# Layer 1 window attention on TensorE: padded heads and values, eight score tiles at once, and the value bias folded into the output bias

### Which function is being tuned?

```python
DIM, HEADS, HD, HALF = 128, 8, 16, 32

def _sliding_window_attn(q, k, v):          # [B, H, S, HD]
    scale = Dh ** (-0.5)
    for o in range(-HALF, HALF + 1):
        s = einsum('bhsd,bhsd->bhs', q, roll(k, -o, axis=2)) * scale
        scores.append(where((pos + o >= 0) & (pos + o < S), s, -inf))
    p = softmax(stack(scores, axis=-1))
    for idx, o in enumerate(range(-HALF, HALF + 1)):
        out = out + p[..., idx:idx + 1] * roll(v, -o, axis=2)
    return out

qkv = (x @ W_qkv + b_qkv)                   # x is the layer norm of h
attn = _sliding_window_attn(q, k, v)        # 8 heads side by side again
h = h + attn @ W_proj + b_proj
```

### What was edited?

- A copy `wqk1` of the query and key weights has each head padded with zeros from 16 to 32 columns. One product with 128 columns then makes four heads, where four products with 16 columns made them, and it fills all 32 partitions of a head.
- The scores contract over 32 rows instead of 16. The masks of `wide[0]` and `wide[1]` are written first, and the score products of both are then issued alternately, so that neighbours in the program go to four row groups and two column groups.
- Values have 32 columns per head instead of 17 (16 features, the ones, and zeros).
- The value bias no longer is a product with one row beside each product of the value projection. It is multiplied once with `W_proj` and added to the output bias (`bpo1`), since the probabilities of a row sum to one.
- The order within a step changes on TensorE, VectorE and ScalarE; the turns of the last step come ahead of the new scores.
- GpSimd prepares more at the start of the stage: the padded weights and the zeros of the values; of the keys it clears only the borders.

```diff
@@ -153,7 +153,7 @@
             "wq": [P, H0 * DH0], "wk": [P, H0 * DH0], "wv": [P, H0 * DH0], "wo": [P, NF, P],
             "bo": [1, P],
             "Ws0": [P, 8], "bs0": [8, 1], "b2_0": [8, P],
-            "wqkv1": [P, 3 * P], "bqk1": [P, 4], "bv1": [1, P], "wp1": [P, P], "bp1": [1, P],
+            "wqkv1": [P, 3 * P], "bqk1": [P, 4], "bv1": [P, 1], "wp1": [P, P], "bp1": [1, P],
             "wqk2": [P, 2 * P], "bqk2": [P, 2], "wvT2": [P, 16, P], "bv2": [P, 16],
             "wo2": [P, 16, P], "bo2": [1, P], "lam": [P, 4, 16],
             "rw2": [P, 16], "rb2": [16, 1], "b2_2": [16, P],
@@ -230,7 +230,8 @@
         used[0] = 0
         q1, k1 = part(2 * TP, 2, TP), part(2 * XW, 2, XW)
-        v1 = [part(2 * NT * H1 * (DH1 + 1), 2 * NT * H1, DH1 + 1) for _ in range(2)]
+        VC = 32
+        v1 = [part(2 * NT * H1 * VC, 2 * NT * H1, VC)]
         p1 = part(2 * 16 * P, 2, 16, P)
         pT1 = part(2 * 16 * P, 2, 16, P)
         assert used[0] <= masks_at
@@ -238,6 +239,8 @@
         OT1 = part(4 * P)
         o1, oT1 = part(2 * P, 2, P), part(2 * P, 2, P)
         nm1, rs1 = part(2 * 16, 2, 16), part(16)
+        v1.append(part(2 * NT * H1 * VC, 2 * NT * H1, VC))
+        wqk1, bpo1 = part(16 * 32, 16, 32), part(P)
         assert used[0] <= AREA - NTT * P
         used[0] = 0
@@ -349,7 +352,8 @@
             + group("tok", [(W[k][:, :], a[k]) for k in ("tokW", "tokv")])
             + group("attn0", [(W[k][:], a[k]) for k in ("wq", "wk", "wv", "wo", "bo")])
             + group("mix0", [(W[k][:], a[k]) for k in ("Ws0", "bs0", "b2_0")])
-            + group("attn1", [(W[k][:], a[k]) for k in ("wqkv1", "bv1", "wp1", "bp1")]
+            + group("attn1", [(W[k][:], a[k]) for k in ("wqkv1", "wp1", "bp1")]
+                    + [(W["bv1"][:], a["bv1"].rearrange("o p -> p o"))]
                     + [(W["bqk1"][32 * j:32 * j + DH1, 2 * i:2 * i + 2],
                         a["bqk1"][(4 * i + j) * DH1:(4 * i + j + 1) * DH1, :]) for i in range(2) for j in range(4)])
             + group("attn2", [(W[k][:], a[k]) for k in
@@ -706,6 +710,9 @@
             pe.wait_ge(loaded["attn1"], n_loads["attn1"])
+            opened(accs[0])
+            mm(accs[0].t[0:1, 0:P], W["bv1"][:, :], W["wp1"][:, :], True, False)
+            filled(accs[0], mm(accs[0].t[0:1, 0:P], ones[:, 0:1], W["bp1"][:, :], False, True), ("bpo1",))
             pe.wait_ge(consts_ready, 4)
             def project1(b):
@@ -713,22 +720,19 @@
                 for what in range(2):
                     for i in range(2):
                         opened(wide[i])
+                        heads = wqk1[:, 8 * what + 4 * i:8 * what + 4 * i + 4, :].rearrange("p a c -> p (a c)")
                         for half in range(2):
-                            for c in range(4):
-                                w = (what * H1 + 4 * i + c) * DH1
-                                ins = mm(wide[i].t[32 * c:32 * c + DH1, half, 0:HALF], W["wqkv1"][:, w:w + DH1],
-                                         xs(b, half * HALF, HALF))
+                            ins = mm(wide[i].t[:, half, 0:HALF], heads, xs(b, half * HALF, HALF))
                         filled(wide[i], ins, ("A1" + "qk"[what], b, i))
                 for q in range(3):
                     ring = accs[q % 2]
                     opened(ring)
                     for j in range(4):
-                        o = ring.t[:, j * P:(j + 1) * P]
-                        mm(o, xT[:, b, 64 * (4 * q + j):64 * (4 * q + j) + P], W["wqkv1"][:, 2 * P:3 * P], True, False)
-                        ins = mm(o, ones[:, :], W["bv1"][:, :], False, True)
+                        ins = mm(ring.t[:, j * P:(j + 1) * P], xT[:, b, 64 * (4 * q + j):64 * (4 * q + j) + P],
+                                 W["wqkv1"][:, 2 * P:3 * P])
                     filled(ring, ins, ("A1v", b, q))
-            def scores1(s, w):
+            def masks1(s, w):
                 b, pr = divmod(s, NP1)
                 if pr == 0 and w == 0:
@@ -739,21 +743,27 @@
                 for j in range(2):
                     mm(wide[w].t[:, j, :], ident16[:, :],
                        wmask2[:, pr:pr + 2, :, :].rearrange("p m a c -> p (m a c)"), True, False)
+
+            def scores1(s):
+
+
+                pr = s % NP1
                 for u in range(2):
                     for i in range(2):
                         for side in range(2):
                             q0 = (2 * pr + u) * P + 64 * side
-                            for j in range(2):
-                                r0 = 32 * (2 * w + j)
-                                ins = mm(wide[w].t[64 * side:64 * side + 64, j, (2 * u + i) * P:(2 * u + i + 1) * P],
-                                         q1[r0:r0 + DH1, i, q0:q0 + 64], k1[r0:r0 + DH1, i, q0:q0 + P],
-                                         False, u + i == 2)
-                filled(wide[w], ins, ("S1", s, w))
+                            for w in range(2):
+                                for j in range(2):
+                                    r0 = 32 * (2 * w + j)
+                                    ins = mm(wide[w].t[64 * side:64 * side + 64, j, (2 * u + i) * P:(2 * u + i + 1) * P],
+                                             q1[r0:r0 + 32, i, q0:q0 + 64], k1[r0:r0 + 32, i, q0:q0 + P],
+                                             False, u + i == 2)
+                                if u + i == 2 and side == 1:
+                                    filled(wide[w], ins, ("S1", s, w))
             def turn1(s, f):
-                if f == 0:
-                    moved("S1", s, 0)
-                    moved("S1", s, 1)
+                if f % 2 == 0:
+                    moved("S1", s, f // 2)
                 ring = turn[f % 2]
                 opened(ring)
                 for j in range(4):
@@ -774,7 +784,7 @@
                         for side in range(2):
                             g, q0 = 2 * (2 * pr + u) + side, (2 * u + i) * P + 64 * side
                             for c in range(4):
-                                ins = mm(accs[0].t[32 * c:32 * c + DH1 + 1, q0:q0 + 64], v1[b % 2][:, g * H1 + 4 * i + c, :],
+                                ins = mm(accs[0].t[32 * c:32 * c + VC, q0:q0 + 64], v1[b % 2][:, g * H1 + 4 * i + c, :],
                                          pT1[:, s % 2, 4 * c + 2 * u + i, 64 * side:64 * side + 64])
                 filled(accs[0], ins, ("O1", s))
@@ -794,10 +804,12 @@
             def out_proj1(s):
                 moved("OT1", s)
+                if s == 0:
+                    moved("bpo1")
                 opened(accs[1])
                 for u in range(2):
                     mm(accs[1].t[:, u * P:(u + 1) * P], oT1[:, u, :], W["wp1"][:, :], True, False)
-                    ins = mm(accs[1].t[:, u * P:(u + 1) * P], ones[:, :], W["bp1"][:, :], False, True)
+                    ins = mm(accs[1].t[:, u * P:(u + 1) * P], ones[:, :], bpo1[0:1, :], False, True)
                 filled(accs[1], ins, ("Y1", *divmod(s, NP1)))
             norm_turn("A1", 0)
@@ -806,14 +818,15 @@
             for s in range(N1 + 3):
                 side_turns("A1", None, 2 * s)
                 if s < N1:
-                    scores1(s, 0)
-                if s >= 3:
-                    out_back1(s - 3)
+                    masks1(s, 0)
                 if 1 <= s < N1 + 1:
                     turn1(s - 1, 0)
                     turn1(s - 1, 1)
                 if s < N1:
-                    scores1(s, 1)
+                    masks1(s, 1)
+                    scores1(s)
+                if s >= 3:
+                    out_back1(s - 3)
                 side_turns("A1", None, 2 * s + 1)
                 if s >= 3:
                     out_turn1(s - 3)
@@ -1195,9 +1208,15 @@
                     gather_results(m, 0)
                 if layer == 1:
                     pl.wait_ge(stage_done, 3)
+                    pl.wait_ge(loaded["attn1"], n_loads["attn1"])
+                    pl.memset(wqk1[:, :, DH1:32], 0.0)
+                    pl.tensor_copy(wqk1[:, :, 0:DH1], W["wqkv1"][:, 0:2 * P].rearrange("p (a d) -> p a d", d=DH1))
                     for o in v1:
+                        pl.memset(o[:, :, DH1 + 1:VC], 0.0)
                         pl.memset(o[:, :, DH1:DH1 + 1], 1.0)
-                    pl.memset(k1[:, :, :], 0.0).then_inc(consts_ready, 1)
+                    for x0 in (0, HALO + TP):
+                        ins = pl.memset(k1[:, :, x0:x0 + HALO], 0.0)
+                    ins.then_inc(consts_ready, 1)
                 for what, b in NORMS:
                     if what[1] == str(layer):
                         rsqrt()
@@ -1399,6 +1418,8 @@
             act.wait_ge(loaded["attn1"], n_loads["attn1"])
+            act.wait_ge(stage_done, 3)
+            evac(accs[0], ("bpo1",), bpo1[0:1, :], accs[0].t[0:1, 0:P])
             act.wait_ge(consts_ready, 4)
             def project1(b):
                 for i in range(2):
@@ -1420,10 +1441,10 @@
             N1 = B * NP1
```

(11 more changed lines are left out.)

### Where does the old version spend its time?

How to read it: one execution, slowest core, us unless ns; L and a number is a source line. 1 busy time by engine, 2 the same in 40 slices (tenths; PEclk the granted TensorE clock), 3 DMA queues, 4 the chain that set the end, 5 groups by cost and what they waited for, 6 DMA issues and landing times. The chain is left out here.

```text
span 2099.9 us, 35836 instructions
## 1 busy us (share of the span) xinstructions
PE 1735.9 (83%) x12790; PEld 1292.5 (62%) x12790; DVE 1125.1 (54%) x2984; ACT 785.4 (37%) x1975; POOL 457.4 (22%) x443
## 2 busy tenths in 40 slices
PE   4999898998995969999495998299575688999984
PEld 2676675675673855677383666189554535689753
DVE  2574674674666333444434877844355622469644
ACT  2453453453451434333122433045321222279610
POOL 3000000000000441100142000246453113334434
PEclk8999999999997887777695988599867798799996
DMA  8000000000001120010222200112211300012201
GB/s 196 1 1 1 9 2 1 9 1 1 9 2 49 46 48 10 9 39 9 58 58 74 81 8 15 32 50 71 53 31 27 112 8 0 6 38 68 51 24 49
DMA packets 84019, 71.21 MB, mean 34 GB/s; under 512 B 13560, under 2 KB 71995, under 8 KB 83465
## 3 DMA queue, kind: packets, MB, share of 16 engines
q1 hardware_dynamic: 73929, 48.58, 8.3%
q0 software_dynamic: 9920, 20.34, 4.4%
HBM read 50.57 MB, written 18.31 MB: 33 GB/s over the span
## 5 line engine op out<-in xcount | busy, mean ns | idle before, releaser
L420 PE MATMUL accs<-shared 128*64 128x128 f32 (+5 forms) x5066 | 429.9, 275 | 53.6 <-DVE shared L1918 26.0
L420 PE MATMUL wide<-shared 128*128 128x128 f32 (+2 forms) x3104 | 434.3, 377 | 29.3 <-ACT shared L1288 22.1
L420 PEld LDWEIGHTS accs<-shared 128*64 128x64 f32 (+3 forms) x5066 | 382.2, 156 | 82.8 <-issue 39.3
L420 PEld LDWEIGHTS wide<-shared 128*128 128x128 f32 (+2 forms) x3104 | 299.3, 193 | 107.7 <-issue 44.6
L1288 ACT ACTIVATE shared<-wide,nm 128x746 f32<-128x746 f32 x240 | 209.8, 879 | 243.5 <-DVE nm L1780 218.8
L1188 POOL TENSOR_TENSOR rstd<-ve,nhalf 128x6 f32<-128x6 f32 x35 | 46.8, 1337 | 1131.6 <-DVE ve L1654 1119.4
L1164 POOL DMA_INDIRECT shared<-xs,idx x172 | 190.0, 1105 | 293.9 <-PE turn L662 120.1
L1780 DVE TENSOR_REDUCE nm<-wide 128x1 f32<-128x746 f32 x192 | 170.5, 930 | 144.7 <-PE wide L420 144.5
L1288 ACT ACTIVATE shared<-wide,shared 128x128 f32<-128x128 f32 x564 | 158.5, 376 | 127.1 <-PE wide L420 81.9
L542 PE MATMUL turn<-ident,shared 128*128 128x128 f32 x1152 | 171.9, 287 | 8.0 <-DVE shared L1759 6.6
L1288 ACT ACTIVATE shared<-turn 128x512 f32<-128x512 f32 (+4 forms) x230 | 112.9, 491 | 175.4 <-PE turn L478 85.1
(11 more groups left out here) (294 smaller groups left out, 2377.4 us busy)
## 6 DMA issues: line engine op xcount, KB each, us to landing
ys<-shared SPq DMA_DIRECT2D x172, 64.0 KB, 1.7
shared<-in_L2w SPq DMA_DIRECT2D x32, 256.0 KB, 5.6
xs<-xn SPq DMA_DIRECT2D x14, 384.0 KB, 2.8
shared<-in_L3w SPq DMA_DIRECT2D x20, 256.0 KB, 5.9
shared<-in_L0w SPq DMA_DIRECT2D x16, 256.0 KB, 4.9
shared<-in_L1w SPq DMA_DIRECT2D x16, 256.0 KB, 4.5
shared<-xs,idx POOLq DMA_INDIRECT x172
w_sh<-in_sh SPq DMA_DIRECT2D x1, 2304.0 KB
```

Of the source, the lines that this page charges most:

```text
L420: return pe.matmul(o, l, r, start=start, stop=stop)
```

### How fast was the old version?

| | before |
|---|---|
| median of 3 runs | 2089.47 us (2087.96 to 2096.02) |
| the profiled execution, its own time | 2101.72 us, of which the span of the profile is 2099.9 us |
| TensorE matmul busy | 1735.9 us (83%), 12790 records |
| TensorE weight load busy | 1292.5 us (62%) |
| VectorE busy | 1125.1 us (54%) |
| ScalarE busy | 785.4 us (37%) |
| GpSimd busy | 457.4 us (22%) |
| mean granted TensorE clock | 0.855 of full speed |

### Did it help?

Run time went down by 1.6%.

| | before | after |
|---|---|---|
| median | 2092.47 us (2087.96 to 2096.02) | 2058.34 us (2056.88 to 2062.12) |
| ratio of the times | | 0.9841 (95% interval 0.9813 to 0.9868) |
| the profiled execution's span | 2099.9 us | 2055.1 us |
| TensorE matmul busy | 1735.9 us | 1662.4 us |
| TensorE weight load busy | 1292.5 us | 1251.7 us |

The change saves 34 us, 1.6%; the forecast was 58 us, and the time lies above its range. Ratios and savings here are of fast runs alone: the kernel before ran seven times beside the first four experiments, once in a slower state at 3273.45 us, and the median of its other six runs is 2092.64 us, while beside the last two experiments it took 2090.33 us.

A forecast was written before the change was run, and what follows sets the result against it. The prediction took TensorE to bound the layer 1 attention (busy 202.41 of 215 us). Bias 46, scores 4 and clock 8 sum to 58 us off 2089.5, giving 2031 us, range 2003 to 2056.

The forecast's parts named there:

- the new order of a step: Layer 1 attention steps: the reordering, like the values' columns, was to give about nothing.
- The fold of the value bias: Layer 1 value projection: dropping one-row bias products ends a row-alternation cost; 59.4 us falls to 13.7, so 46 us go.
- The clock: Work behind the bias stretch, where the granted clock fell to 0.50, runs more often at full clock: 8 us.
- The scores: Layer 1 score products: eight tiles at once instead of four save between 0 and 15 us, put at 4.
- The padding and GpSimd's preparation: Layer 1 stage: values' columns give about nothing; GpSimd's longer preparation ends before the first normalisation needs it.
- The strongest way to the other side: Layer 1 steps: padded tiles don't overlap, clock stays 0.50; 69 us longer, ending at 2100 us; chance of slower 0.03.
- the term for the values: Layer 1 value projection: the 46 us forecast for taking out its one-row bias products.

The follow-up runs named there:

- the first four experiments: Two moves within the new order 2058.69 us; four score products at a time 2056.56; value bias fold alone on the kernel before 2041.37; bias over 128 rows there 2044.43.
- the last two experiments: The changed kernel in the old order of a step, 2028.44 us, and the changed kernel without the padding, 2052.36 us.

### Why was the prediction wrong?

The forecast was 2031 us, and the kernel took 2058.34 us instead of 2092.47 us: faster, as forecast, but by 34 us and not by 58. The main cause of the gain is the value bias, which no longer is a one-row product beside each value product: that alone, on the kernel before, saves 51 us. The main cause of what is missing is the new order of a step, which gave about 30 us back. The forecast had put it at nothing, without a reason.

- **The fold of the value bias: right in kind, 46 us forecast, 41 us measured.** The prediction read 309 ns a record as the price of alternating between 128 rows and one row. The reading is too high: the records of the two groups overlap, and 59.4 us is their sum. From start to end the four value projections took 52.7 us, 274 ns a record, and 11.8 us after the change. The fold alone took 2041.37 us, 51 us less than the kernel before. That it is not the number of products that costs was shown by keeping all 48 bias products but contracting them over 128 rows: 2044.43 us, 48 us less, with 0.44 us from one value product to the next instead of 0.83 us. The Trainium skill, "TensorEngine Tiling (Array Packing)", section "Tiling Modes", says that changing the tiling mode drains TensorE; the 0.83 us would fit that, if one row against 128 rows is such a change, which no run here shows.
- **The clock: right in kind, 8 us forecast.** It reached further than the projections. With the fold alone the unchanged score products went from 36.5 to 29.3 us, and the mean granted clock of the stage from 0.73 to 0.88. Of the 51 us of the fold 41 are the projections themselves, which leaves 10 us for all else, the clock above all. With the bias over 128 rows the projections account for 31 of 48 us, which leaves 17 us. These remainders are differences between medians and profiles of single executions, good to some us.
- **The scores: 4 us forecast.** TensorE's matmul time for them fell by 21 us (36.5 to 15.5), part of it by the clock. With four products at a time and all else as in the change, a step's scores take 1.62 us instead of 1.21 us, and the kernel took 2056.56 us, not more than with eight. So what the eight tiles are worth in this order, 6 us of TensorE's time, could not be told from nothing at the end.
- **The new order of a step: the step that failed.** The prediction said that it gives about nothing, and that time taken from TensorE reaches the end almost whole. In the profiled executions TensorE's work in the stage fell by 69 us (222.41 to 153.45), the stage by 37 us; TensorE's idle time rose from 14.6 to 46.6 us. The change with its fold and padding but in the old order of a step took 2028.44 us (ratio 0.9722, interval 0.9679 to 0.9766), against 2058.34 us (0.9841, 0.9813 to 0.9868) in the new order. It makes four score products at a time; beside the new order with four at a time (2056.56 us) the order alone is 28 us. In the old order the two halves of the scores stand apart, and TensorE has turns and the second half to do while VectorE and ScalarE treat the first. In the new order it issues both halves together, has 0.66 us of work left, and then waits 2.45 us for VectorE to scale an older output, which stands behind 2.35 us of maxima. Moving the scaling between the maxima, and turns ahead of the wait, cut that wait from 22.8 to 5.0 us in all, and the kernel still took 2058.69 us: the values product then waited for a copy that stands behind ScalarE's exponentials (12.8 us). So no repair of the one wait was enough. The reading that fits all these runs is that, with the scores in one piece, the output of an older step is queued behind the new scores on VectorE and on ScalarE both; which of the reordered queues costs how much was not measured one by one.
- **The padding and GpSimd's preparation: nothing forecast, no effect to be told.** Without them the changed kernel took 2052.36 us, ratio 0.9820 (0.9798 to 0.9843), which overlaps the change's interval. In the old order the padded kernel was not slower than the unpadded one either (2028.44 us against 2041.37 us, intervals that overlap). The padding is not where the 30 us went.
- **The strongest way to the other side** was a clock of 0.50 through all the steps. It did not come: the mean of the stage was 0.83. But it was lower than the 0.93 of the same change in the old order, where TensorE idles less.

So the sum of the forecast, 58 us, is close to what the fold and the padding give in the old order, 2090.33 - 2028.44 = 62 us. That closeness is in part luck: that kernel doesn't have the eight tiles at once, for which the sum has 4 us, and the term for the values was 5 us too high.

What stays open is why the granted clock is lower in the new order. Of the 30 us, 26 are more idle time of TensorE (46.6 against 20.3 us) and the rest is more busy time (153.45 against 149.75 us). The scores take 11 us less in the new order, so TensorE's other work takes some 15 us more there, at a mean clock of 0.83 against 0.93; whether the idle time causes the lower clock is not shown. It is open too whether another arrangement of the queues could keep eight tiles at once without the waits. Only one was tried.

### What carries over to other kernels?

When TensorE is the bottleneck, ask of a reordering what TensorE has left to do while the other engines treat what it has just made; a faster product in one piece can be worth less than a slower one in two halves. A saving on the bottleneck counts only until the chain through the other engines' in-order queues is as long as its work: here 69 us less work, 37 us less stage. A bias as a one-row product beside full products was dear here (0.83 us for the pair, against 0.44 us with 128 rows in both); fold it into a later constant, or contract it over all the rows.

### What did the runs show of the hardware?

- Weight loads to four row groups (four sets of 32 partitions) overlap further than loads to two. In the changed kernel 64 loads of 64 columns took 0.97 us in four row groups; with the fold alone 32 took 0.86 us in two, both at the full clock. It did not come from the zeros: 16 rows without padding gave the same 1.21 us for 64 score records, and padded rows in two row groups at a time gave 1.10 us for 32. The neighbours in four row groups also go to two PSUM tiles instead of one; no run separates that. Timelines of the weight load, the change and then the fold alone:

```profile
801.70 0.97 PEld L424 LDWEIGHTS wide<-shared 32*64 32x64 f32 x64 [0.42 <-issue]
```

```profile
848.75 0.86 PEld L422 LDWEIGHTS wide<-shared 16*64 16x64 f32 x32 [0.42 <-issue]
```

  The Trainium skill, "TensorE: Matmul & The Clock Gate", section "Part 3: Packing small matmuls — row/col tiling", says that a weight load overlaps with matmuls in flight only when its row group differs; these loads are in keeping with it.
- A TensorE that is busy without a gap can still fall to the half clock: with the one-row products the granted clock went from 1.00 to 0.50 within each of the four value projections, in the first at 5.00 us busy of 5.00. With the same number of products over 128 rows it was 1.00 through all four. It fell there too, 5 us behind the first one, with masks and scores and then 2.07 us of idle time before the fall and no one-row product; so a fall doesn't need one-row products.
- Full bias products cost little beside no bias products at all: 2044.43 us with 96 more records, 2041.37 us with the fold alone, with overlapping intervals. The records themselves take 10.5 us (21.9 against 11.4 us for the four projections); where the other 7 us were won back the runs don't say.
